# A selective-scan and low-rank-sum FFN block in float32: channel tiles outside the states, B applied through diagonal matrices

## The edit

The order of the units becomes batch, channel tile, state. `diag` holds for each state four 128x128 diagonal matrices with B of 128 positions on the diagonal, made by ScalarE (the first six of batch 0 by GpSimd). A unit's `dbu` is now four matmuls of the transposed product against those diagonals; a product is added by one matmul of the identity against 512 columns, in channel layout, and the gate and two sets of transposes follow for each channel tile. The FFN's norm is taken out of the activations: each column's mean is subtracted from the summed weights, and the reciprocal deviation (with the 1/sqrt(8) in it) scales the FFN's output. The factors are summed by DMAs that accumulate. z is normed and gated by one activation with scale and bias. The loads that the first projection waits for are only its own two.

```diff
 @@ sizes
-    SDBU = 2
-    SDA = 2 * ET
-    SST = ET
-    SPR = 2 * ET
-    LAG = ET
+    SDBU = 3
+    SACC = 2
+    SDA = 8
+    SST = 5
+    SPR = 4
+    LAG = 6
 @@ TensorE
+            def unit(k):
+                b, e, n = unit_of(k)
...
+                if n == 0:
+                    pe.wait_ge(dut_ready, ET * b + e + 1)
+                if k >= SDBU:
+                    pe.wait_ge(scanned, k - SDBU + 1)
+                for t in range(TT):
+                    last = nc.tensor.matmul(dbu[k % SDBU][:, t * P:(t + 1) * P], du_t[:, e, t], diag[:, n, t],
+                                            start=True, stop=True)
+                last.then_inc(dbu_ready, 1)
+
+            def add(k):
...
+                    nc.tensor.matmul(acc[q % SACC][:], d_diag[:, e], u[:, u_slot(b, e)], start=True,
+                                     stop=False).then_inc(u_used, 1)
+                pe.wait_ge(multiplied, k + 1)
+                nc.tensor.matmul(acc[q % SACC][:], ident[:], prod[:, k % SPR], start=False,
+                                 stop=(n == NS - 1)).then_inc(summed, 1)
...
-                for t in range(TT):
-                    last = nc.tensor.transpose(dbu[k % SDBU][:, t * P:(t + 1) * P],
-                                               bx_t[:, n % 2, t, e * P:(e + 1) * P], ident[:])
...
-                for j in range(TT):
-                    last = nc.tensor.matmul(acc[j][:, e * P:(e + 1) * P], prod[:, k % SPR, j * P:(j + 1) * P],
-                                            ident[:], start=False, stop=(n == NS - 1), is_transpose=True,
-                                            skip_group_check=True)
...
-            pe.wait_ge(w_proj_in, 16 * 4)
+                    if b == 0 and j == 0:
+                        pe.wait_ge(in_in, 16)
...
+                elif kind == "gt":
+                    pe.wait_ge(y_gated, k + 1)
...
+                elif kind == "x1t":
+                    pe.wait_ge(x1_ready, k + 1)
...
+                elif kind == "wmean":
+                    pe.wait_ge(f_in, 16 * (RANK - 1))
+                    for c in range(ET):
+                        last = nc.tensor.matmul(bank[:], mean_w[:], w_ffn[:, c], start=(c == 0), stop=(c == ET - 1))
+            for k in range(UNITS):
+                unit(k)
+                if k >= LAG:
+                    add(k - LAG)
+                for s in pe_at.get(k, ()):
+                    stage(*s)
+            for k in range(UNITS - LAG, UNITS):
+                if k >= UNITS - 2:
+                    ffn_early(NB - 1, k - UNITS + 4)
+                add(k)
 @@ ScalarE
-                    for j in range(TT - late_tiles(n)):
-                        nc.scalar.activation(bx_t[:, n % 2, j], du_t[:, b % 2, j], ACT.Copy,
-                                             scale=bt[:, b % 2, j, DR + n:DR + n + 1]).then_inc(bx_ready, 1)
+                    for t in range(TT):
+                        nc.scalar.activation(diag[:, j, t], ident[:], ACT.Copy,
+                                             scale=bt[:, b % 2, t, DR + j:DR + j + 1]).then_inc(diag_ready, 1)
 @@ VectorE
-                    nc.vector.tensor_scalar(zs[:, j], xin[:, b % 2, j], mv[:, j, 0:1], rstd[:, j:j + 1],
-                                            ALU.subtract, ALU.mult).then_inc(z_normed, 1)
-                    nc.vector.tensor_scalar(delta[:, b % 2, j], bank_of(kind, b, j)[:], b_dt[:, j:j + 1], None,
-                                            ALU.add).then_inc(dt_biased, 1)
-                    nc.vector.tensor_scalar(work[:, j], delta[:, b % 2, j], SOFTPLUS_LINEAR, None,
-                                            ALU.min).then_inc(dt_capped, 1)
+                    nc.vector.tensor_scalar(soft[:, k % 2], bank_of[kind, b, j][:], b_dt[:, j:j + 1], SOFTPLUS_LINEAR,
+                                            ALU.add, ALU.min).then_inc(dt_capped, 1)
-                    nc.vector.tensor_scalar(h[:, j], h[:, j], mv2[:, j, 0:1], rstd2[:, j:j + 1],
-                                            ALU.subtract, ALU.mult).then_inc(h_ready, 1)
-                for j in range(TT - late_tiles(n), TT):
-                    nc.vector.tensor_scalar(bx_t[:, n % 2, j], du_t[:, b % 2, j], bt[:, b % 2, j, DR + n:DR + n + 1],
-                                            None, ALU.mult).then_inc(bx_late_ready, 1)
 @@ GpSimd
-                nc.gpsimd.tensor_tensor(w_ffn[:, j], zs[:, j] if r == 1 else w_ffn[:, j], (zs, h)[r % 2][:, j],
-                                        ALU.add).then_inc(f_added, 1)
+                elif kind == "du":
+                    nc.gpsimd.tensor_tensor(soft[:, k % 2], delta[:, j], u[:, u_slot(b, j)], ALU.mult).then_inc(
+                        du_ready, 1)
+                elif kind == "factor":
+                    nc.gpsimd.dma_start(w_ffn[:], factors[j].rearrange("(k p) e -> p k e", p=P),
+                                        accum_op=ALU.add).then_inc(f_in, 16)
```

More of the change, by code:

```diff
@@ L1 @@
+import math
 from contextlib import ExitStack
@@ L35 @@
[L35 to L65, removed]
+PE_AT = dict(conv=(-42, -39, -34, -31), xproj=(-18,), bt=(-16,), dt=(-15, -1, 15, 31), dut=(-5, 11, 27, 43),
+             gt=(22, 38, 54, 70), x1t=(27, 43, 59, 75), ffn0=(), ffn=(80, 81, 83, 84))
@@ new lines @@
+ACT_AT = dict(conv=(-38, -35, -32, -28), usilu=(-18,), zrstd=(-19,), zsilu=(-18,), xproj=(-17,), bt=(-14,),
+              dt=(-9, 7, 23, 39), dut=(-1, 15, 31, 47), x1t=(30, 46, 62, 78), rstd=(81,),
+              diag=tuple(-11 + 3 * n // 2 for n in range(16)))
+DVE_AT = dict(tap=(-40, -39, -38, -37, -36, -35, -34, -33, -32, -30, -29, -27), zstat=(-33, -29, -26, -24),
+              dt=(-15, 1, 17, 33), soft=(-9, 7, 23, 39), gate=(20, 36, 52, 68), x1=(24, 40, 56, 72),
+              part=(), stats=(73, 74, 75, 76), ffn=(82, 83, 85, 86))
@@ L68, in ssm_ffn_kernel, with schedule @@
+def schedule(batches, units, every, first, last):
+    at = {}
+    for b in range(batches):
+        table = {**every, **(first if b == 0 else {}), **(last if b == batches - 1 else {})}
+        for kind, places in table.items():
+            for j, place in enumerate(places):
+                if place is not None:
+                    at.setdefault(units * b + place, []).append((kind, b, j))
+    return at
 def ssm_ffn_kernel(nc, x, ctxT, winT, per_channel, xprojT, dtprojT, factors, ffn_bias, identity, out):
@@ L78, in ssm_ffn_kernel, with before, behind @@
     KT = DM // P
[L79 to L84, removed]
+    LOG_SCALE = -0.5 * math.log(RANK)
+    assert L == DI == 512 and NS == 16 and DC == 4 and ET == TT == 4 and NB >= 2
+    UE = NS
+    UB = ET * UE
+    UNITS = NB * UB
     GROUPS = 4
     NG = NS // GROUPS
-    SDBU = 2
-    SDA = 2 * ET
-    SST = ET
-    SPR = 2 * ET
-    WARM = 5
-    F_EARLY = 5
-    LAG = ET
[L94 to L108, removed]
+    SDBU = 3
[3 more added lines that the diff above has]
+    SPR = 4
+    SU = 6
+    SZ = 6
+    LAG = 6
+    WARM = 6
+    EARLY = 6
+    pe_at = schedule(NB, UB, PE_AT, FIRST_PE, LAST_PE)
+    act_at = schedule(NB, UB, ACT_AT, FIRST_ACT, {})
+    dve_at = schedule(NB, UB, DVE_AT, FIRST_DVE, LAST_DVE)
+    pool_at = schedule(NB, UB, POOL_AT, FIRST_POOL, LAST_POOL)
+    def before(at):
+        return [s for place in sorted(at) if place < 0 for s in at[place]]
+    def behind(at):
+        return [s for place in sorted(at) if place >= UNITS for s in at[place]]
     def unit_of(k):
-        return k // UB, k % UB // ET, k % ET
+        return k // UB, k % UB // UE, k % UE
     with ExitStack() as ctx:
@@ L156, in ssm_ffn_kernel @@
         prod = sb("prod", [P, SPR, L])
[L158 to L163, removed]
+        gated = sb("gated", [P, 2, L])
+        h_t = sb("h_t", [P, ET, L])
+        xst = sb("xst", [P, TT, 2, 6])
+        xmv = sb("xmv", [P, TT, 2])
+        xln = sb("xln", [P, TT])
+        xrs = sb("xrs", [P, TT])
         warm = state[:, 0]
         dbu = [ctx.enter_context(nc.psum_tensor(f"dbu{i}", [P, L], F32)) for i in range(SDBU)]
[L168 to L185, removed]
+        acc = [ctx.enter_context(nc.psum_tensor(f"acc{i}", [P, L], F32)) for i in range(SACC)]
+        spare = [ctx.enter_context(nc.psum_tensor(f"spare{i}", [P, L], F32)) for i in range(3)]
         c_dram = nc.dram_tensor("c_scratch", [NB, NS, L], F32, kind="Internal").ap()
-        w_proj_in = sem("w_proj_in")
-        w_small_in = sem("w_small_in")
+        in_in = sem("in_in")
         ctx_in = sem("ctx_in")
-        x_in = sem("x_in")
-        f_in = [sem(f"f_in{i}") for i in range(2)]
+        chan_in = sem("chan_in")
+        ident_in = sem("ident_in")
+        xp_in = sem("xp_in")
+        dtw_in = sem("dtw_in")
+        bias_in = sem("bias_in")
+        x_in = [sem(f"x_in{i}") for i in range(2)]
+        f0_in = sem("f0_in")
+        f_in = sem("f_in")
         c_stored = sem("c_stored")
@@ L227, in ssm_ffn_kernel @@
         dut_ready = sem("dut_ready")
-        bank_free = [sem(f"bank_free{i}") for i in range(2)]
-        bx_ready = sem("bx_ready")
```

(267 more changed lines are left out.)

457 lines of the change are left out of this document (238 added, 219 removed), and 3 rows, old and new, of the table PE_POINTS.

## The computation

```python
def reference(x, ctx, ...):            # x (4,512,512), ctx (4,512,256)
    z = layernorm(x)                    # the batch's 512x512 block is read as (channel, time)
    xc = in_proj_w @ ctx^T              # 512 channels from 256
    u = silu(causal_conv4(xc) + conv_b)
    dt_lo, Bm, Cm = split(x_proj_w @ u) # 16, 16, 16 rows
    delta = softplus(dt_proj_w @ dt_lo + dt_proj_b)
    for t: state = state * exp(delta[t] * A) + delta[t] * u[t] * Bm[t]   # for each of 16 states
           y[t] = sum over states of state * Cm[t]
    x = x + transpose((y + D * u) * silu(z))
    W = sum over the 8 factors          # each 512x512
    return x + layernorm(x) @ W / sqrt(8) + bias
```

## Where the time went without the edit

| what | value |
|---|---|
| median of 3 runs | 576.25 us (576.18 to 576.59) |
| profiled execution, span | 577.7 us |
| TensorE (PE) busy | 449.0 us, 78% |
| weight loads (PEld) busy | 327.6 us, 57% |
| VectorE (DVE) busy | 500.4 us, 87% |
| ScalarE (ACT) busy | 391.7 us, 68% |
| GpSimd (POOL) busy | 392.9 us, 68% |
| granted TensorE clock, 193 to 546 us | 0.96 to 0.97 of full speed |

### One profiled run, no edit

How to read it: one execution, slowest core, us unless ns; L and a number is a source line. 1 busy time by engine, 2 the same in 40 slices (tenths; PEclk the granted TensorE clock), 3 DMA queues, 4 the chain that set the end, 5 groups by cost and what they waited for, 6 DMA issues and landing times. The chain is left out here.

```text
span 577.7 us, 7831 instructions
## 1 busy us (share of the span) xinstructions
PE 449.0 (78%) x2650; PEld 327.6 (57%) x2650; DVE 500.4 (87%) x555; ACT 391.7 (68%) x648; POOL 392.9 (68%) x304
## 2 busy tenths in 40 slices
PE   6644977398758884999878884999867867999857
PEld 2212756376547663756556664866545756677633
DVE  1576898689999999989999999989999999999772
ACT  1534874589777787688757777788758685998220
POOL 0383788586678497775758487666758687989830
PEclk8875897799799999899989998899999989999969
DMA  8469121003010100000018100000018000000001
GB/s 280 154 221 362 75 74 36 0 1 149 24 49 11 65 1 1 1 18 20 1 40 339 61 1 1 1 26 11 1 48 333 25 0 1 19 20 19 20 0 73
DMA packets 13463, 37.31 MB, mean 65 GB/s; under 512 B 1568, under 2 KB 1696, under 8 KB 11376
## 3 DMA queue, kind: packets, MB, share of 16 engines
q1 hardware_dynamic: 13424, 36.82, 17.3%
HBM read 32.49 MB, written 4.33 MB: 64 GB/s over the span
## 5 line engine op out<-in xcount | busy, mean ns | idle before, releaser
L336 POOL TENSOR_TENSOR prod<-state,c_row 128x512 f32<-128x512 f32 x256 | 336.2, 1340 | 134.0 <-DVE state L594 113.2
L594 DVE TENSOR_TENSOR_SCAN state<-decay,dbu 128x512 f32<-128x512 f32 x256 | 295.0, 1200 | 26.2 <-issue 8.8
L688 PE MATMUL dbu<-ident,bx_t 128*128 128x128 f32 x1024 | 172.0, 294 | 60.2 <-DVE state L594 53.7
L688 PEld LDWEIGHTS dbu<-ident,bx_t 128*128 128x128 f32 x1024 | 122.1, 149 | 114.3 <-DVE state L594 75.0
L440 ACT ACTIVATE bx_t<-du_t,bt 128x512 f32<-128x512 f32 x224 | 144.0, 710 | 60.5 <-PE dbu L688 59.0
L445 ACT ACTIVATE decay<-delta,a_neg 128x512 f32<-128x512 f32 x256 | 165.0, 709 | 4.3 <-DVE state L594 3.9
L711 PE MATMUL acc<-ident,prod 128*128 128x128 f32 x1024 | 162.5, 284 | 4.3 <-POOL prod L336 4.2
L711 PEld LDWEIGHTS acc<-ident,prod 128*128 128x128 f32 x1024 | 127.1, 147 | 6.0 <-POOL prod L336 6.0
L674 PE MATMUL spare<-w_ffn,h_t 128*128 128x512 f32 x96 | 46.3, 611 | 0.0
L662 PE MATMUL spare<-ident,zs 128*128 128x128 f32 x64 | 12.6, 336 | 24.4 <-DVE zs L520 24.4
L501 DVE TENSOR_SCALAR bx_t<-du_t,bt 128x512 f32<-128x512 f32 x32 | 28.0, 875 | 2.4 <-ACT du_t L411 1.9
(11 more groups left out here) (65 smaller groups left out, 387.5 us busy)
## 6 DMA issues: line engine op xcount, KB each, us to landing
c_row<-c_scratch SPq DMA_DIRECT2D x16, 1024.0 KB, 6.9
xin<-x SPq DMA_DIRECT2D x4, 1024.0 KB, 6.9
zs<-factors SPq DMA_DIRECT2D x4, 1024.0 KB, 8.9
h<-factors SPq DMA_DIRECT2D x4, 1024.0 KB, 10.3
out<-xin SPq DMA_DIRECT2D x16, 256.0 KB, 2.0
ctx_t<-ctxT SPq DMA_DIRECT2D x4, 512.0 KB, 5.3
w_in<-winT SPq DMA_DIRECT2D x1, 512.0 KB, 3.7
bias_row<-ffn_bias SPq DMA_DIRECT2D x1, 256.0 KB, 8.3
```

Source lines behind the costliest of these rows:

```text
L336: nc.gpsimd.tensor_tensor(prod[:, k % SPR], state[:, k % SST], c_row[:, n], ALU.mult).then_inc(multiplied, 1)
L594: nc.vector.tensor_tensor_scan(state[:, k % SST], decay[:, k % SDA], dbu[k % SDBU][:], 0.0, ALU.mult, ALU.add).then_inc(scanned, 1)
L688: last = nc.tensor.transpose(dbu[k % SDBU][:, t * P:(t + 1) * P], bx_t[:, n % 2, t, e * P:(e + 1) * P], ident[:])
```

## Timing with the edit

Change in run time: +11.8%.

The changed kernel took 643.91 us (median of four runs, 642.82 to 645.11) beside 576.42 us for the kernel before (576.18 to 576.66): a ratio of 1.118, 95% interval 1.115 to 1.121. It is 67.5 us slower.

What follows compares the result with a forecast made beforehand. The prediction took TensorE to become the bound, with a sum of about 595 us: 35 us to the first scan, 583 us of TensorE's work behind it and 9 us of tail make 627 us, range 606 to 648.

Steps and rivals of the forecast that it cites:

- The bound moves from VectorE to TensorE: Middle, between the scans: TensorE's unit goes from 0.87 to 1.75-1.8 us, its sum about 595 us, more than the old kernel.
- The start: Before the first scan: awaiting one channel tile instead of four brings the first scan from 56.8 to near 35 us.
- The sum: Whole kernel: 35 us to the first scan, 583 us of TensorE's work, 9 us behind the last add, 627 us.
- The D term: TensorE's other work per batch: D term put at 0.9 us of about 34 us.
- The dt matmuls: TensorE's other work per batch: dt put at 3.4 us of about 34 us.
- the 12 us counted ahead of the first scan: Start: about 12 us of TensorE's sum was taken to lie ahead of the first scan.
- The end: Behind the last add: some 9 us of gate, copies, last output and store that aren't TensorE's.
- The strongest way to the other side: Units: diagonal matmuls and add run at 0.44 us, VectorE bounds at about 107 us a batch, near 485 us; faster 0.03.

## Afterwards

### Why the prediction was right, and where a size was off

**The bound moves from VectorE to TensorE: right, and this is the main cause of the 67.5 us.** The prediction said that the four float32 matmuls against the diagonals and the one over 512 columns cost TensorE 1.75 to 1.8 us a unit where eight transposes had cost 0.87, and that TensorE's sum alone then exceeds the old kernel's time. The trace after has 1.75 us a unit, and TensorE busy for 581.3 of the 585 us between first and last scan. Put into the old kernel with nothing else changed, ordinary matmuls in place of the transposes took it from 575.5 to 701.0 us. Put into the changed kernel (B left out of the result, the diagonals still made), transposes in place of the matmuls took it from 643.9 to 513.8 us. So the form of TensorE's work costs 126 us in the old order and 130 in the new. Everything else in the change together gains 57 us where both kernels use ordinary matmuls (701.0 to 643.9) and 62 us where both use transposes (575.5 to 513.8). Cost less gain is 68.4 us by either pair, since both start from the same 575.5 us and end at the same 643.9; measured beside each other, the two kernels differ by 67.5 us.

Two pages of the Trainium skill bear on this price. The Trainium skill's page Perfetto Trace Analysis, under Transposes, asks that a logical transpose be issued as a transpose and not as a standard matmul; it gives no time, and the traces agree, 0.44 against 0.89 us for four blocks of 128x128. The changed kernel's own two groups aren't plain transposes, though: one multiplies by B on the diagonals, the other adds the product without turning it. The Trainium skill's page FP8 and Floating Point Precision, under TensorE Precision Notes, says that true FP32 takes four passes through the array; the traces show two records for each float32 matmul and 0.86 us for 512 columns, and no run here shows passes one by one.

**Where the gain went.** What the change takes off the other engines is real: VectorE is busy for 421.7 instead of 500.4 us and ScalarE for 319.6 instead of 391.7. It became waiting of these engines. GpSimd waits 215.6 us for the add that frees its product buffer, and VectorE 75.5 us for its scan input. With both kinds of transposes in the new kernel and B left out the gain can be seen, in three parts: first scan at 34.9 instead of 56.8 us (21.9), the stretch from the first to the last scan's start 456.5 instead of 487.7 us (31.2), and from there to the end 20.6 instead of 33.2 us (12.6). Part of the 31.2 us is the scaling by B, which the old kernel does on ScalarE and VectorE (144.0 and 28.0 us) and this one leaves out; no run separates it from the rest. Between the two kernels with ordinary matmuls, both with B in the result, the middle gains 25.6 us (608.8 to 583.2), and most of that is idle time of TensorE: 22.9 us against 3.7.

**The start: right.** It was put at 35 us for the first scan and came at 36.7.

**The sum: 627 us forecast, 643.9 measured; the main size that was off is TensorE's sum.** The prediction added 35 us up to the first scan, 583 us of TensorE's work behind it, and 9 us behind the last add that aren't TensorE's. Here are two stretches of the changed kernel, from the first scan to the last gate and from there to the end (length, then TensorE's busy time), and the D term's matmuls (min/median/max ns, first and last start; 32 records are 16 matmuls):

```profile
36.66:631.00 594.34, 590.64 (x3004) 390.13 (x3003) 403.34 (x433) 301.91 (x605) 370.55 (x297) 1.00 0.18 49
631.00:643.10 12.10, 6.50 (x16) 2.92 (x16) 5.99 (x14) 1.18 (x3) 1.27 (x1) 0.86 0.23 87
```

```profile
L628 PE MATMUL acc<-u,d_diag x32: 592/594/595, 44.4 to 597.4; 128*128 128x512 f32 x32
```

TensorE's sum behind the first scan was 590.6 + 6.5 = 597.1 us, 14.1 more than the 583. The D term (D times u, added to the sums) is 10.2 of these: the prediction counted it as 0.9 us a batch, one matmul, but it is one for each channel tile, four a batch, and at 0.86 us each that is 13.8 us instead of 3.6. The dt matmuls were too cheap as well. The prediction had 0.86 us for each; a unit with one in it looks like this:

```profile
61.45 1.02 PE L631 MATMUL acc<-prod,ident 128*128 128x512 f32 x2
62.40 1.12 PE L684 MATMUL spare<-xdbl,w_dt 16*128 16x512 f32 x2
63.45 1.16 PE L614 MATMUL dbu<-diag,du_t 128*128 128x128 f32 x8
64.45 1.02 PE L631 MATMUL acc<-prod,ident 128*128 128x512 f32 x2
```

From 61.45 to 64.45 are 3.00 us, where the prices of the sum give 0.86 + 0.86 + 0.89 = 2.61: 0.39 us more, an estimated 5.5 us for the 14 dt matmuls behind the first scan. 10.2 and 5.5 are 1.6 us more than the 14.1, so the other terms together, the 12 us counted ahead of the first scan among them, nearly cancel. TensorE's idle time ahead of the last gate, 3.7 us, had no term, and the first scan was 1.7 us late. The end went the other way: of the 12.1 us behind the gate's start 6.5 are TensorE's, so the part that isn't is 5.6 us, 3.4 less than the 9. Together 627 + 14.1 + 3.7 + 1.7 - 3.4 = 643.1 us, the span. The end's overestimate hid a part of the miss, and the time came within 4.1 us of the upper bound of 648.

**The strongest way to the other side: not taken.** It needed the ordinary matmuls to run at the transposes' 0.44 us, and put the kernel near 485 us then. They ran at 0.89 and 0.86 us. With real transposes in both places the kernel took 513.8 us, not 485, and the stretch between the first and the last scan, in which VectorE is busy for 388 us and TensorE for 384, took longer than either sum, 457 us. VectorE's scans waited 23.0 us of it for the decays from ScalarE, and 26.4 us for nothing that the profile names; which wait a change would give back, no run shows.

### What to carry to other kernels

Before work is moved to an engine because it has idle time, add up its whole sum at the price of the new form: here about 90 us of idle time met 223 us of added work, an estimate (256 units, 0.87 us more in each). In float32 a transpose and an ordinary matmul against the identity do the same job and differed by a factor of two in TensorE's time here. Count matmuls from the loops before a sum is used: one term taken once a batch instead of once a channel tile was most of the forecast's miss. And while the engine that gets the work has slack, the work is mostly absorbed (about 115 us cost 29); once it has none, nearly all of it is paid (110 us less work gave 98 back).

### What the runs showed of the hardware

The granted clock was 0.94 of full speed on average in the old kernel's middle, with TensorE busy for 399.8 of 490 us, 0.97 with the add as matmuls (475 of 514), and 1.00 in the changed kernel (581 of 585); 1.00 is the 2.4 GHz level, and an average below it mixes the two levels, 1.2 and 2.4 GHz. The busy share alone doesn't tell it: the old kernel with ordinary matmuls (587 of 610 us) and the new one with transposes (384 of 457) both had 0.98. In the changed kernel's tail TensorE stood idle for 0.88, 0.88 and 0.68 us between short groups, and from 634 to 637 us the granted clock was 0.56 on average; a matmul over 512 columns then took 1.87 us to the next start instead of 0.86:

```profile
633.34 0.63 PE L707 MATMUL spare<-ident,xin 128*128 128x128 f32 x4 [0.88 <-DVE xin L550]
...
634.64 2.08 PE L715 MATMUL spare<-w_ffn,h_t 128*128 128x512 f32 x2 [0.68 <-ACT h_t L459]
...
636.51 1.66 PE L715 MATMUL acc<-w_ffn,h_t 128*128 128x512 f32 x2
```

The changed kernel's transposes ran between matmuls without a loss: this group of four took 0.44 us to the next start.

```profile
89.31 0.60 PE L689 MATMUL spare<-ident,soft 128*128 128x128 f32 x4
89.75 0.60 PE L707 MATMUL spare<-ident,xin 128*128 128x128 f32 x4
```

One matmul over 512 columns costs 0.86 us and four of 128 columns, each with its own weights, 0.89 us: a fresh load of weights for every 128 columns cost 0.03 us a group. A matmul of 16 rows between groups of 128 rows cost more than one of 128: it made its unit 0.39 us longer than the sum of the three prices (61.45 to 64.45 us above).
